# Local attention passes that start a tile and a half early, with the exponents divided on VectorE before they are turned

## The edit

The inverse sums no longer go by GpSimd, TensorE and ScalarE. VectorE multiplies the exponents of a unit by their inverse sum in SBUF (`divide`), the turn of the exponents waits for that, and ScalarE copies the product with the values (`keep_o`) where VectorE multiplied it. Beside it, the end of a pass makes the next pass's values of tile 0, its queries and keys of tile 1, and turns the queries and keys of tile 0; the next pass begins with its scores. Some of the last product's output goes to the bank `OB` for that. The preparation of the first pass stands ahead of the loop. The diff, cut to its core (`turn_q`, `turn_k` and `query_key`, `values` are the old functions, split or moved ahead of the loop):

```diff
 # GpSimd
-                    def spread(g):
-                        gp.wait_ge(rden_ready.sem, rden_ready.now(i, g))
-                        if g > 1:
-                            gp.wait_ge(av_done.sem, av_done.now(i, g - 2))
-                        gp.tensor_tensor(RD[:, g % 2, :, :], rden[:, g, :].unsqueeze(2).to_broadcast([P, UH, HDL]),
-                                         ones[:].unsqueeze(1).to_broadcast([P, UH, HDL]), ALU.mult).then_inc(rd_ready.sem, 1)
...
 # TensorE: turn_e(g)
-                            at(exp_done, g)
+                    at(e_ready, g)
...
 # TensorE: times_v(g)
-                            at(rd_ready, g)
-                            for k in range(UH // 2):
-                                ins = pe.transpose(OB[:, (2 + k) * P:(3 + k) * P], RD[:, g % 2, 2 * k:2 * k + 2, :].rearrange("p a b -> p (a b)"), ident[:])
                             ins.then_inc(av_done.sem, 1)
...
 # TensorE: start of a pass
-                        values(0)
-                        if l == 0:
-                            pe.wait_ge(x2_ready.sem, x2_ready.prev(i, N // 2 - 1))
-                        turn_qk(0)
-                        query_key(1, 0)
                         scores(0)
-                        query_key(1, 1)
+                        if l:
+                            turn_x2(b, 2 * NG - 1)
+                        query_key(2, 0)
                         for n in range(N):
                             scores(2 * n + 1)
                             if n:
                                 times_v(2 * n - 1)
                             turn_e(2 * n)
-                            if n + 2 < N:
+                            if n and n + 2 < N:
                                 query_key(n + 2, 0)
...
                             if n + 1 < N:
                                 scores(2 * n + 2)
+                            if n == 0:
+                                pe.wait_ge(x2_ready.sem, x2_ready.prev(i, N // 2 - 1))
                             times_v(2 * n)
                             turn_e(2 * n + 1)
...
 # TensorE: end of a pass
                             for s in range(S):
                                 down(q, s)
+                                if q < NG - 1:
+                                    continue
+                                if s == 1:
...
+                                    at_pass[0] = i + 1
+                                    values(0)
+                                    query_key(1, 0)
+                                    query_key(1, 1)
+                                    at_pass[0] = i
+                                    at(x2_ready, 2 * NG - 2)
+                                    at_pass[0] = i + 1
+                                    turn_q(0)
+                                    at_pass[0] = i
+                                if s == 2:
+                                    at(x2_ready, 2 * NG - 3)
+                                    at_pass[0] = i + 1
+                                    turn_k(0)
...
 # ScalarE
-                        def keep_r(g):
-                            at(av_done, g)
-                            if g:
-                                at(ot_ready, g - 1)
-                            a.copy(RB[:].rearrange("p a b -> p (a b)"), OB[:, 2 * P:4 * P]).then_inc(r_kept.sem, 1)
+                def keep_o(g):
+                    n, u = g // 2, g % 2
+                    at(av_done, g)
+                    if n > 1 and u == 0:
+                        at(y_done, n - 2)
+                    a.copy(OT[:, n % 2, u * (IC // 2):(u + 1) * (IC // 2), :].rearrange("p a b -> p (a b)"), OB[:, 0:2 * P]).then_inc(ot_ready.sem, 1)
...
 # VectorE
-                        def inverse(g):
+                        def divide(g):
                             at(exp_done, g)
                             v.reciprocal(rden[:, g, :], den[:, g, :]).then_inc(rden_ready.sem, 1)
-                        def head_out(g):
-                            n, u = g // 2, g % 2
-                            at(r_kept, g)
-                            if n > 1 and u == 0:
-                                at(y_done, n - 2)
-                            v.tensor_tensor(OT[:, n % 2, u * (IC // 2):(u + 1) * (IC // 2), :].rearrange("p a b -> p (a b)"), OB[:, 0:2 * P],
-                                            RB[:].rearrange("p a b -> p (a b)"), ALU.mult).then_inc(ot_ready.sem, 1)
+                            at(rden_ready, g)
+                            keys = slice(0 if g > 1 else P, 2 * P)
+                            v.tensor_tensor(E[:, g % 2, :, keys], E[:, g % 2, :, keys],
+                                            rden[:, g, :].unsqueeze(2).to_broadcast([P, UH, 2 * P])[:, :, keys], ALU.mult).then_inc(e_ready.sem, 1)
...
                         for n in range(N):
-                            inverse(2 * n)
+                            divide(2 * n)
                             if n + 1 < N:
                                 rotated(n + 1)
                                 scale_k(n + 1)
                             mask_max(2 * n + 1)
-                            if n:
-                                head_out(2 * n - 1)
                             if n > 1:
                                 h_parts(n - 2)
                             if n + 1 < N:
                                 mask_max(2 * n + 2)
                             if n > 1:
                                 h_whole(n - 2)
-                            inverse(2 * n + 1)
-                            head_out(2 * n)
+                            divide(2 * n + 1)
...
                             for p in range(2):
-                                if ahead and (p == 0 or l == 0):
+                                if ahead:
                                     at_pass[0] = i + 1
-                                    first_tile() if p == 0 else scale_k(0)
+                                    if p == 0:
+                                        first_tile()
+                                    else:
+                                        scale_k(0)
+                                        sum_squares(1)
+                                        rotate(1)
                                     at_pass[0] = i
                                 x2_out(q, p)
```

More of the change, by code:

```diff
@@ L2070, in _ @@
             def _(gp):
-                for q in (rs_ready, rn_ready, rd_ready, h_sum, hrs_ready):
+                for q in (rs_ready, rn_ready, h_sum, hrs_ready):
                     q.start(gp)
@@ L2150, in turn_xs, with at, query_key @@
                     turn_pair(XS, 2 * j, xa_turned)
+                at_pass = [0]
+                def at(q, n):
+                    pe.wait_ge(q.sem, q.now(at_pass[0], n))
+                def query_key(n, m):
+                    if n and m == 0:
+                        at(qk_read, n - 1)
+                    for k in range(DC):
+                        ins = pe.matmul(QK[:, m * 512:(m + 1) * 512], XTA[:, k, n * P:(n + 1) * P], wqkv[:, k, m * INNER:(m + 1) * INNER],
+                                        start=(k == 0), stop=(k == DC - 1))
+                    if m:
+                        ins.then_inc(qk_done.sem, 1)
@@ new lines, in values, with turn_rows @@
+                def values(n):
+                    if n > 3:
+                        at(hn_ready, n - 4)
+                    elif n > 1:
+                        at(v_kept, n - 1)
+                    for k in range(DC):
+                        ins = pe.matmul(VB[:], XTA[:, k, n * P:(n + 1) * P], wqkv[:, k, 2 * INNER:3 * INNER], start=(k == 0), stop=(k == DC - 1))
+                    ins.then_inc(v_done.sem, 1)
+                def turn_rows(n, m, done):
+                    for k in range(IC):
+                        ins = pe.transpose(T[m][:, k * P:(k + 1) * P], RQ[:, m, k * P:(k + 1) * P], ident[:])
+                    ins.then_inc(done.sem, 1)
@@ new lines, in turn_q, with turn_k, scores @@
+                def turn_q(n):
+                    at(q_ready, n)
+                    if n:
+                        at(ep_kept, 2 * n - 2)
+                    turn_rows(n, 0, q_turned)
+                def turn_k(n):
+                    at(k_ready, n)
+                    if n:
+                        at(eo_kept, 2 * n - 2)
+                    turn_rows(n, 1, k_turned)
+                def scores(g):
+                    n, u = g // 2, g % 2
+                    if u == 0:
+                        at(qt_ready, n)
+                        at(kt_ready, n)
+                    if g:
+                        at(nm_ready, g - 1)
+                    for h in range(UH):
+                        pair, r = u * (UH // 2) + h // 2, h % 2
+                        rows = slice(r * HDL, (r + 1) * HDL)
+                        first = r * 512 + h // 2 * 2 * P + (P if n == 0 else 0)
+                        ins = pe.matmul(SC[:, first:r * 512 + (h // 2 + 1) * 2 * P], QT[rows, pair, :],
```

(243 more changed lines are left out.)

220 lines of the change are left out of this document (55 added, 165 removed).

## What the kernel has to compute

```python
q, k, v = jnp.split(shift_token(x) @ wqkv, 3, axis=-1)       # 8 heads of 64
q, k = rotary_xpos(l2norm(q) * qs, l2norm(k) * ksc)
sim = einsum('bhwid,bhwjd->bhwij', bq, bk)                   # a tile of 128 queries, 256 keys: its own tile and the one before
sim = jnp.where(mask, -big, sim)
attn = softmax(sim, axis=-1)
o = einsum('bhwij,bhwjd->bhwid', attn, bv)
x = x + o @ wo
h = layernorm(shift_token(x))
a, g = jnp.split(h @ w1 + b1, 2, axis=-1)
x = x + (a * gelu(g)) @ w2 + b2
```

## Where the time went without the edit

| | |
|---|---|
| median of 3 runs | 3178.43 us (3173.35 to 3179.14) |
| profiled execution | 3179.36 us, its span 3177.4 us |
| TensorE busy | 2939.0 us, 92% |
| TensorE weight loads | 1940.0 us, 61% |
| VectorE busy | 1746.3 us, 55% |
| ScalarE busy | 1470.3 us, 46% |
| GpSimd busy | 702.3 us, 22% |
| mean granted TensorE clock | 0.963 |

### Profiler output for the unedited kernel

The page is one execution under the profiler, slowest core; times in us unless marked ns, Lnnn a source line. Parts: engine busy times, 40 slices in busy tenths (PEclk is TensorE's granted clock), DMA queues, the critical chain, the costliest instruction groups (busy, mean ns, idle before and its releaser), DMA issues.

```text
span 3177.4 us, 53882 instructions
## 1 busy us (share of the span) xinstructions
PE 2939.0 (92%) x18120; PEld 1940.0 (61%) x18121; DVE 1746.3 (55%) x4990; ACT 1470.3 (46%) x4048; POOL 702.3 (22%) x894
## 2 busy tenths in 40 slices
PE   8979999996999979999789999899989999899997
PEld 4557777774565657777556565565655656566564
DVE  5546666663222237777665464645646456474563
ACT  5546666661111116666455362544625446264451
POOL 5511221111000014333032131322313223131220
PEclk9989999998999989999899999999999999999998
DMA  4482322221000011110211001111011110201102
GB/s 131 124 263 63 99 90 68 84 78 37 22 21 23 20 50 33 41 40 26 94 22 52 30 11 39 55 50 31 10 58 37 50 32 9 67 27 50 32 11 73
DMA packets 154229, 171.17 MB, mean 54 GB/s; under 512 B 34081, under 2 KB 142933, under 8 KB 149749
## 3 DMA queue, kind: packets, MB, share of 16 engines
q1 hardware_dynamic: 149173, 149.38, 15.7%
q0 software_dynamic: 4800, 18.49, 1.7%
HBM read 104.72 MB, written 54.71 MB: 50 GB/s over the span
## 4 chain that ended last, share of the span: by engine, by line
PE 29%; DVE 12%; issue 6%; ACT 4%; DMA 0%; DVEq 0%; POOL 0%; SPq 0%; ACTq 0%; POOLq 0%
PE s_T L2300 5%; PE s_QK L2290 4%; PE s_SC L2290 3%; PE s_QK L2174 3%; DVE s_SBE L2634 3%; ACT s_SBE L2430 2%; PE s_T L2256 2%; PE s_OB L2243 2%; PE s_SC L2209 2%; PE s_VB L2186 2%; PE s_T L2228 2%; DVE s_ss L2554 2%; DVE s_M L2563 1%; DVE s_RQ L2617 1%; DVE s_M L2559 1%
## 5 line engine op out<-in xcount | busy, mean ns | idle before, releaser
L2634 DVE CUSTOM_DVE_ANT_0 s_SBE<-s_SC,s_mask,s_rn 128x256 f32<-128x256 f32 (+1 forms) x512 | 208.1, 461 | 197.9 <-issue 185.8
L2430 ACT ACTIVATE s_SBE<-s_SBE,s_nm 128x256 f32<-128x256 f32 (+1 forms) x512 | 248.2, 490 | 85.1 <-DVE s_nm L2634 85.1
L2097 POOL TENSOR_TENSOR s_rn<-s_ssm,s_mhalf 128x16 f32<-128x16 f32 x64 | 185.8, 2903 | 433.6 <-DVE s_ssm L2555 433.6
L2174 PE MATMUL s_QK<-s_wqkv,s_XTA 128*128 128x512 f32 x512 | 258.4, 632 | 11.8 <-DVE s_M L2563 11.8
L1688 ACT ACTIVATE s_E<-s_SC,s_mn 128x154 f32<-128x154 f32 x512 | 194.3, 392 | 137.8 <-DVE s_mn L1735 137.8
L1246 PE MATMUL s_A<-gate_up,s_XT 128*128 x560 | 254.8, 598 | 2.8 <-ACT s_XT L1299 2.8
L943 ACT ACTIVATE s_E<-s_E,s_pm 128x1178 f32<-128x1178 f32 x128 | 162.4, 1270 | 45.8 <-DVE s_pm L1069 45.8
L838 PE MATMUL s_T<-ident,s_E 128*128 128x128 f32 (+1 forms) x1280 | 178.4, 278 | 1.4 <-ACT s_E L943 1.1
L1305 ACT ACTIVATE s_SG<-s_A 128x512 f32<-128x512 f32 x70 | 41.8, 597 | 296.2 <-PE s_A L1246 296.1
L838 PEld LDWEIGHTS s_T<-ident,s_E 128*128 128x128 f32 (+1 forms) x1280 | 135.9, 137 | 61.5 <-ACT s_E L943 49.8
L1246 PEld LDWEIGHTS s_A<-gate_up,s_XT 128*128 128x128 f32 x560 | 106.1, 192 | 109.0 <-issue 106.2
(11 more groups left out here) (318 smaller groups left out, 6444.5 us busy)
## 6 DMA issues: line engine op xcount, KB each, us to landing
scratch_regions<-s_zero SPq DMA_DIRECT2D x32, 516.0 KB, 5.6
s_w<-in_w SPq DMA_DIRECT2D x9, 1368.0 KB
s_wqkv<-in_wqkv SPq DMA_DIRECT2D x8, 1536.0 KB, 7.0
s_X<-in_x SPq DMA_DIRECT2D x64, 128.0 KB, 2.6
gate_up<-in_gate_up SPq DMA_DIRECT2D x8, 1024.0 KB, 19.1
scratch_x<-s_X SPq DMA_DIRECT2D x64, 128.0 KB, 2.1
s_wo<-in_wo SPq DMA_DIRECT2D x9, 512.0 KB, 7.3
s_X<-scratch_regions SPq DMA_DIRECT2D x35, 129.0 KB, 2.0
```

What stands on the lines that cost most here:

```text
L2097: gp.tensor_tensor(rn[:, n % 2, :, :].rearrange("p h a -> p (h a)"), ssm[:], mhalf[:], ALU.pow).then_inc(rn_ready.sem, 1)
L2174: ins = pe.matmul(QK[:, m * 512:(m + 1) * 512], XTA[:, k, n * P:(n + 1) * P], wqkv[:, k, m * INNER:(m + 1) * INNER], start=(k == 0), stop= ...
L2430: ins = a.activation(E[:, g % 2, h, keys], SM[:, g % 2, h, keys], ACT.Exp, scale=-1.0, bias=nm[:, g, h:h + 1], accum_out=den[:, g, h:h + 1])
L2634: ins = v.tensor_tensor_reduce(SM[:, g % 2, h, skip:], SC[:, h % 2 * 512 + h // 2 * 2 * P + skip:h % 2 * 512 + (h // 2 + 1) * 2 * P], mask ...
```

## Timing with the edit

The edit cost 2.9% of the run time.

The changed kernel takes 3269.6 us (median of four runs, 3262.65 to 3275.66) against 3176.76 us for the kernel before, a ratio of 1.0292 with a 95% interval of 1.0268 to 1.0317: slower by 92.8 us. The profiled execution has a span of 3260.8 us. TensorE is busy for 2936.4 us (2939.0 before), so on balance the added time is time in which it waits.

What follows compares the result with a forecast made beforehand. The prediction took TensorE to bound the local layers. The divide's +112 us, the seams' about -60 and a useless last preparation's about +6 made +58 us, so 3236 us, 8 times in 10 within 3170 to 3290.

Steps and rivals of the forecast that it cites:

- The stall in the full tiles: In a tile's odd half, TensorE waits 2.2 us for VectorE's divide behind the next masked maximum; net 2.0 us a tile.
- The divide's total: Seven tiles of each of eight passes lose 2.0 us each to the divide, +112 us.
- the even divide fits ahead of its turn: In a tile's even half, VectorE's product of 1.2 us fits ahead of TensorE's turn of the exponents.
- The seams: At passes' starts: 14 us to win at each of three batch seams, 3 to 5 at the others, about -60 us.
- a last preparation that is of no use: The last pass prepares a pass that never comes, about +6 us.
- The sum: Over the whole kernel, +112, about -60 and about +6 us give +58 us, so 3236 us.
- The strongest way to the other side: In the tiles the stall mostly hides, 0.5 us lost each, seams give fully, near 3130 us; faster had chance 0.19.

## Afterwards

### Why the prediction was right

The main cause of the measured 92.8 us (1.0292, interval 1.0268 to 1.0317) is the place of the divide in VectorE's order: for the second half of a tile, the odd half, it stands behind the masked maximum of the next tile. TensorE cannot turn these exponents before the divide, has 1 us of other work to do, and waits 2.12 to 2.24 us in each of the seven tiles of a pass that have a next one. With only that divide moved ahead of the maximum, the kernel took 3157.2 us, 112.4 us less than the changed kernel's 3269.6 and 14 us less than the kernel before as measured beside it. Some 30 of these 112 us are put down to TensorE's granted clock, which fell behind some of the waits; spare work in the wait shows the size of it.

- **The stall in the full tiles: right.** The prediction built it from the scores' start, VectorE's arrival at the reciprocal and the price of an operation of the same size (the row it took is a sum of two tiles, not a product), and got 2.2 us; the trace shows 2.23 us, and a product of 1.25 us for the 1.2 assumed. It took off the two turns of 0.27 us that go, added 0.3 us for later keys and exponents, and had 2.0 us a tile. In a tile that the clock doesn't slow it is 1.92 us (16.55 us less 14.63).
- **The divide's total: too small.** The prediction had 112 us, 56 tiles of 2.0 us. The divide alone, with the passes started as before, cost 172.6 us. Two things are missing. The first is the clock, which the prediction took as unchanged without a reason: behind some of the waits of 2.23 us TensorE's granted clock fell from the full level towards the half, 0.72 over one stretch of 6 us, the values' four matmuls took up to 3.58 us for 1.88, and 18 of the 40 tiles from the third to the seventh of a pass took some 1.6 us more. With four spare matmuls (1.98 us) put into the waits of six tiles a pass, no such tile was slowed, and the time fell by 35.7 us to 3233.93 us, or by 30 us when each kernel is counted from the kernel before as measured beside it. The second is the waits outside the 56. TensorE waited 79 times for the divide, 163.5 us in all; the other 23, before the turn of the first (even) half in the first and second tile and of the odd half in the last, are some 40 us, where the kernel before waited 20.4 us for exponents. With the divide alone the turn of the first tile's even half waited 5.15 us, for 2.09 us before. The prediction held that the even divide fits ahead of its turn; that is so from the third tile on.
- **The seams: right in size, not all in their place.** 60 us were predicted, 54 after 6 us for a last preparation that is of no use, which was not timed by itself. The early start alone, with the old way of the inverse sums put back, gained 70.8 us (3100.43 us). But 23.5 us of TensorE's waiting that went with it lay within the feed-forward part, four waits of up to 5.9 us behind work of VectorE that the change also puts later, and the window from which the prediction took its 14 us a seam holds one of them. At a seam itself the divide takes back most of the gain. From the last gate matmul of the feed-forward part to the scores of the third tile, one seam of two batches took 52.94 us before, 49.04 with the early start alone, 54.96 with the divide alone and 50.47 with both, where the first tiles wait for the divide (2.00, 2.13 and 0.91 us).
- **The sum: low by 35 us, and partly lucky.** 58 us were predicted and 93 measured, 3236 against 3269.6, inside the range and on the predicted side. The clock's some 30 us are about the whole of the miss. The other two errors, the waits left out and the seams that gained more than assumed, go against each other, and that they nearly cancel is luck.
- **The strongest way to the other side didn't come.** It had the wait mostly hidden, 0.5 us a tile. In this order nothing hid it: VectorE was idle for 2.47 us just before the maximum, but the exponents were complete only for the last 0.43 us of that, and the maximum's own 1.7 us came next.

What stays open: with the divide moved, the kernel is still 56.8 us slower than with the early start alone (3157.2 against 3100.43). With the divide moved, the even turn waits 0.73 us in four tiles of each pass, 2.3 to 2.5 us in the second tile, and the odd turn 2.7 us in the last, and the first tile's even turn up to 2.0 us; TensorE's waits for the divide sum to 76.2 us. How much of that is the product's length and how much, once more, its place in VectorE's list was not separated. Why the clock fell behind some of the waits and not behind others stays open too.

### What to carry to other kernels

When work moves to an engine that has room, look at where it lands in that engine's list: the instruction just ahead of it, and what that one waits for, price it better than its own duration or the busy share (VectorE was busy 71% of the stretch before). Here a 1.2 us product cost 2.23 us a tile in one place, and its move past one neighbour gave back 107 to 112 us. Look at the first and last tiles too, where the neighbours are others. Two changes in one diff should be timed apart: this one hid 71 us of gain under some 170 us of loss, and up to a third of that gain came with moves of other work that the change was not named for.

### What was not expected of the hardware

- Behind waits of 2.23 us, one in a tile of 16.5 us, the granted clock fell, but not each time: 18 of the 40 tiles from the third to the seventh of a pass were slowed. More work for TensorE in the wait, four matmuls that nobody needs, made the kernel faster by 30 to 36 us.
- VectorE's scaling of the keys, 128x512 in SBUF, took 951 ns in the kernel before, 947 ns in the kernel with the early start alone, and 690 ns in the changed kernel, where GpSimd no longer spreads the inverse sums beside it; with the divide alone, also without the spread, it took 691 ns. The Trainium skill's page "SBUF — State Buffer", section "SBUF: two separate sides", says that a VectorE operation with two SBUF inputs and a GpSimd operation that reads SBUF lock a shared port pair against each other; the four means agree with it, though no run here was made to test it.
